# Scores and PV interleaved block by block, and half of the weight casts on VectorE, in an eight-core attention and soft-MoE layer

## The chip, the cores and the metric

The program runs on all 8 cores of one Trainium2 chip; each core does two of the 16 batch elements on its own, and nothing is exchanged. Times are device microseconds of the slowest core.

## The reference

The layer is attention, LayerNorm, a soft mixture of experts, LayerNorm. B = 16, T = C = 2048, 16 heads of 128 over 4 K/V heads, 16 experts of 128 slots, hidden size 512. Cut to what matters:

```python
q, k = rope(x @ wq), rope(x @ wk);  v = x @ wv
scores = q @ k^T / sqrt(128)
p_g = softmax(where(causal, scores, neg))            # tk <= tq
p_l = softmax(where(local, scores, neg))             # k_start <= tk <= tq - (i_blk - k_start)
att = 0.5 * (p_g @ v + p_l @ v) @ wo
x = layernorm(x + att)
x_n = l2norm(x * gamma + beta);  mu_n = l2norm(mu, 0)
logits = einsum('bnd,des->bnes', x_n, mu_n)
slot_in = einsum('bnd,bnes->besd', x_ln, softmax(logits, over e))
h = gelu(slot_in @ W1[e] + b1[e]);  slot_out = h @ W2[e] + b2[e]
out = slot_out @ softmax(logits, over e and s)
x = layernorm(x + out)
```

## The kernel before

Everything lies in one SBUF tensor, `AR`, cut into views by hand; `pb0` to `pb7` are the eight PSUM banks. A small class records instructions and waits; each engine then replays its own list in the order in which the source wrote it. `p.need(engine, token)` is a wait on the semaphore values stored under that token, and one semaphore per engine (T, S, V, Pq) counts TensorE, ScalarE, VectorE and GpSimd. All matmuls share one line (L283, `mm`), all activations L294 or L292 (`sc_act`), all loads L250 (`dma_in`, on SyncE's queue), all weight casts L275. Barriers stand between the stages.

**Weights** are f32 in memory and bf16 in the matmuls. `stream2` brings 128x2048 of them in two halves: half 0 through staging buffer `wst[0]`, half 1 through `wst[1]`, each a 512 KB load and then a cast to bf16 by GpSimd. A load waits until the cast of the buffer's last content is done; a cast waits for its load and until the target (`xTv`, `wsb[0]`, `wsb[1]`, ...) is free.

**An element** runs through these stages:
1. Load and cast xT, wk, wv; K projection with rope (`rope_evac`: L336 and L338 on ScalarE, L344, L345 and L347 on VectorE); V projection.
2. 16 heads: stream wq of the head into `wsb[0]`, Q projection in four column blocks, all through bank 6, with rope. Then four column groups g of 512 queries. Group g has key blocks j = 0 to 4g+3, the last four on the diagonal. A score matmul writes bank j % 2, an exp by ScalarE writes `ebuf[j % 8]`; on the diagonal 128 columns go through `dscr` and a mask multiply on VectorE (L506). The PV matmul adds into bank 2, and a matmul with a single column of twos (`sm_two`) adds the softmax sums into bank 4. Then the local window's four pieces go into banks 3 and 5 (masks at L542), VectorE takes the reciprocals of both sums (L576, L577), two f32 matmuls replicate them over the partitions into banks 2 and 3, and VectorE multiplies and adds (L591, L593, L596) into `oTv` and so frees bank 2.
3. wo streamed, projection, LayerNorm, per block of 128 tokens.
4. Router: per half of the tokens and per expert, `mu` streamed, squared (L730), column norms by matmul (L740 to L756), scaled (L760), 32 matmuls, exp.
5. W1, per expert: transposes, 64 `slot_in` matmuls, transposes, b1 loaded and replicated by a matmul and copied by VectorE (L879), W1 streamed in four quarters (qd) through `wsb[0]` and `wsb[1]` with four matmuls each, bias add (L899), gelu.
6. W2, per expert: transposes, b2 loaded and cast by VectorE (L929), W2 streamed in four quarters (hc) with four matmuls each, four matmuls for b2, evacuation by ScalarE.
7. Combination matmuls, LayerNorm, output.

Of the kernel before, what the change touches and what calls it, by code (L numbers as in the profile page):

```python
# [7 lines left out]

F32 = mybir.dt.float32
BF16 = mybir.dt.bfloat16  # L10
U8 = mybir.dt.uint8
AF = mybir.ActivationFunctionType
ALU = mybir.AluOpType
# [19 lines left out]
def host_constants():  # L33
    d = HD
    inv_freq = 1.0 / (10000.0 ** (np.arange(0, d, 2, dtype=np.float64) / d))
    t = np.arange(T, dtype=np.float64)
    freqs = t[:, None] * inv_freq[None, :]
    emb = np.concatenate([freqs, freqs], axis=-1)
    s4 = float(d) ** -0.25
    cs = np.stack([np.asarray((np.cos(emb).T * s4).astype(BF)),  # L40
                   np.asarray((np.sin(emb).T * s4).astype(BF))])
# [70 lines left out]
def build_program(lite=False, debug=False, phases=7, nelem=NELEM, a0stop=9, ropemode=2):  # L112
# [16 lines left out]
    d_cs = nc.dram_tensor("cs", [2, 128, T], BF16, kind="ExternalInput").ap()  # L129
# [20 lines left out]
    with st:  # L150
# [2 lines left out]
        AR = E(nc.sbuf_tensor("AR", [128, TOTAL], U8)).ap()  # L153

        def v(off, dtype, cols, rows=128):
            esz = {F32: 4, BF16: 2}[dtype]
# [75 lines left out]
        irow = v(R6 + 4352, F32, 128, rows=1)  # L232
        irow2 = v(R6 + 4864, F32, 128, rows=1)
        dumpb = v(R6, BF16, 2048)
        cosv = v(R7, BF16, 2048)
        sinv = v(R7 + 4 * KB, BF16, 2048)
        xrc = v(R7, F32, 2048)
        qsv = v(R8, BF16, 2048)
        xnc = v(R8, BF16, 2048)
# [18 lines left out]
            return p.c(sem)  # L258

        def stream2(dram_ap, dst_bf, nm):  # L260
            tk = 0
            three_d = len(dram_ap.shape) == 3
            for hf in range(2):
                sl = rr[0] % 2
                rr[0] += 1
                if three_d:
                    src = dram_ap[:, 2 * hf:2 * hf + 2, :]
                    dst_st = wst[sl].rearrange("p (a n) -> p a n", n=dram_ap.shape[2])
                else:
                    src = dram_ap[:, hf * 1024:(hf + 1) * 1024]  # L270
                    dst_st = wst[sl]
                dma_in(dst_st, src, f"wst{sl}")
                p.need("gpsimd", f"wst{sl}.rdy", nm + ".free")
                p.op("gpsimd", lambda e, d=dst_bf[:, hf * 1024:(hf + 1) * 1024], s=wst[sl]:
                     e.tensor_copy(out=d, in_=s), inc=[("Pq", 1)])  # L275
                p.mark(f"wst{sl}.free", "Pq")
                tk = p.c("Pq")
            p.set_tok(nm + ".rdy", Pq=tk)
            return tk

        def mm(out_ap, lhsT, rhs, start, stop, inc=False):
            p.op("tensor", lambda e, o=out_ap, l=lhsT, r=rhs, s=start, t=stop:
# [4 lines left out]
        def bnm(b):  # L287
            return PBN[id(b)]
# [122 lines left out]
        for el in range(nelem):  # L411
# [12 lines left out]
            for nm, dsrc, slabs in (("wk", d_wk, wkb_slab), ("wv", d_wv, wvb_slab)):  # L424
                for q in range(4):
                    ap = dsrc[q * 512:(q + 1) * 512, :].rearrange("(a p) n -> p a n", p=128)
                    stream2(ap, slabs[q], f"{nm}{q}")
                p.set_tok(nm + ".rdy", Pq=p.c("Pq"))

            if a0stop < 3:  # L430
                continue
# [29 lines left out]

            for h in (HEADS if phases >= 2 else []):
                kv = h // 4
                tq = stream2(d_wq[h], wsb[0], "wsbq")
# [17 lines left out]
                for g in range(4):  # L482
                    jmax = 4 * g + 3
                    etok = {}
                    for w0 in range(0, jmax + 1, 8):
                        wave = list(range(w0, min(w0 + 8, jmax + 1)))
                        for j in wave:
                            pp = j - 4 * g
                            c0 = max(0, pp) * 128
                            b = PB[j % 2]  # L490
                            p.need("tensor", bnm(b) + ".free")
                            if j == 0:
                                p.need("tensor", "qs.rdy")
                            mm(b.ap()[:, c0:512], kTv[kv][:, j * 128:(j + 1) * 128],
                               qsv[:, g * 512 + c0:(g + 1) * 512], True, True, inc=True)
                            tmm = p.c("T")
                            p.wait("scalar", "T", tmm)
                            p.need("scalar", f"eb{j % 8}.free")
                            vtk = 0
                            if pp >= 0:  # L500
                                ds = dscr[j % 2]
                                p.need("scalar", f"ds{j % 2}.free", "ropescr.used")
                                sdiag = sc_act(ds, b.ap()[:, c0:c0 + 128], AF.Exp)
                                p.wait("vector", "S", sdiag)
                                p.need("vector", f"eb{j % 8}.free")
                                vtk = vt_op(lambda e, j=j, c0=c0, ds=ds: e.tensor_tensor(  # L506
                                    out=ebuf[j % 8][:, c0:c0 + 128], in0=ds, in1=sm_tri,
                                    op=ALU.mult))
                                p.set_tok(f"ds{j % 2}.free", V=vtk)
                                if c0 + 128 < 512:  # L510
                                    sc_act(ebuf[j % 8][:, c0 + 128:512], b.ap()[:, c0 + 128:512],
                                           AF.Exp)
                            else:
                                sc_act(ebuf[j % 8], b.ap(), AF.Exp)
                            stk = p.c("S")
                            p.set_tok(bnm(b) + ".free",
                                      **({"S": stk, "V": vtk} if vtk else {"S": stk}))
                            etok[j] = (stk, vtk)
                        if w0 == 0:
                            p.need("tensor", "pb2.free", "pb4.free", "vt.rdy")  # L520
                        for j in wave:
                            pp = j - 4 * g
                            c0 = max(0, pp) * 128
                            stk, vtk = etok[j]
                            p.wait("tensor", "S", stk)
                            if vtk:
                                p.wait("tensor", "V", vtk)
                            mm(PB[2].ap()[:, c0:512], vtv[j][:, kv * 128:(kv + 1) * 128],
                               ebuf[j % 8][:, c0:512], j == 0, j == jmax)
                            mm(PB[4].ap()[0:1, c0:512], sm_two, ebuf[j % 8][:, c0:512],  # L530
                               j == 0, j == jmax, inc=(j == wave[-1]))
                        twave = p.c("T")
                        for j in wave:
                            p.set_tok(f"eb{j % 8}.free", T=twave)
                    eltile = {}
                    for isub in range(4):
                        i = 4 * g + isub
# [285 lines left out]
            for e_ in EXPS:  # L823
# [87 lines left out]
            for e_ in EXPS:  # L911
# [19 lines left out]
                p.need("tensor", "pb0.free", "pb1.free", "pb2.free", "pb3.free")  # L931
                for hc in range(4):
                    slw = hc % 2
                    tkw = stream2(d_w2[e_, hc * 128:(hc + 1) * 128, :], wsb[slw], f"wsbF{slw}")
                    p.wait("tensor", "Pq", tkw)
# [133 lines left out]
```

How the kernel before makes its waits and increments, by code:

```python
    def replay(self, eng_name, eng, sems):  # L100
        for ev in self.events:
            if ev[0] != eng_name:
                continue
            if ev[1] == "op":
                inst = ev[2](eng)
                for s, a in ev[3]:
                    inst.then_inc(sems[s], a)
            else:
                eng.wait_ge(sems[ev[2]], ev[3])
```

## Time and profile before

| | |
|---|---|
| median of 3 runs | 10081.34 us (10073.23 to 10084.01) |
| profiled execution, its own time | 10072.99 us |
| its span, slowest core | 10071.3 us |
| spans of the eight cores | 10031.1 to 10071.3 us |
| mean granted TensorE clock of the cores | 0.703 to 0.706 |
| busy share of TensorE, VectorE, ScalarE, GpSimd | 62%, 22%, 21%, 9% |
| read from memory, written | 556.17 MB, 83.89 MB |

The busy share is a mean over stages that differ. The granted clock is a share of TensorE's full speed: 1.00 is 2.4 GHz, 0.50 is 1.2 GHz. The chain of waits is followed back from the last instruction, each step to what released it. A row of the timeline may hold several instructions of one kind (x4); the bracket behind it says how long the engine stood idle before it and what ended that. A "DMA" step of the chain reaches from the load's issue to its landing.

### The profile page before, as it was taken

To read this page: it belongs to the slowest core of one execution; us is meant where nothing else is said; L and a number is where in the kernel's file an instruction comes from. 1 tells how busy PE (TensorE), PEld (TensorE's weight loads), DVE (VectorE), ACT (ScalarE), POOL (GpSimd) and SP (SyncE) were. 2 spreads that over 40 slices of the span, in tenths; PEclk is the share of its full clock that TensorE was granted. 3 is DMA by queue.
4 is the path that set the end of the run, shared out by engine and by line. 5 is a ranking of instruction groups with operands and counts; after the bars stand their busy time and mean duration, and the time that the engine had idled before them with its cause. 6 is when DMAs were issued, how large, how long until landed. Compare 5 with 4: busy or idle time off the path is not lost.

```text
span 10071.3 us, 77979 instructions; the slowest of 8 cores (10031.1 to 10071.3 us)
## 1 busy us (share of the span) xinstructions
PE 6232.7 (62%) x21410; PEld 2238.1 (22%) x21410; DVE 2250.9 (22%) x3807; ACT 2132.5 (21%) x4678; POOL 943.1 (9%) x868
## 2 busy tenths in 40 slices
PE   4666666666466666744746666666665666667457
PEld 2111111111122222311311111111111222222113
DVE  0332333333142210000213233333331421100002
ACT  1212211121133322211212122112211333222112
POOL 2000000000101112232020000000001011121320
PEclk9666666666687777755976666666666877777568
DMA  4000000000232223344230000000002322233442
GB/s 113 9 9 5 8 9 9 5 9 0 97 137 81 67 84 111 107 152 149 113 121 9 9 5 9 9 9 5 9 1 93 139 82 67 84 114 104 159 151 113
DMA packets 195246, 645.11 MB, mean 64 GB/s; under 512 B 18127, under 2 KB 18128, under 8 KB 178424
## 3 DMA queue, kind: packets, MB, share of 16 engines
q1 hardware_dynamic: 181016, 556.24, 17.2%
q10 hardware_dynamic: 13824, 83.89, 2.0%
q8 instruction: 202, 3.31, 0.1%
q14 instruction: 204, 1.67, 0.1%
HBM read 556.17 MB, written 83.89 MB: 64 GB/s over the span
## 4 chain that ended last, share of the span: by engine, by line
PE 46%; DMA 17%; DVE 15%; ACT 10%; issue 7%; POOL 3%; ACTq 0%; DVEq 0%; SPq 0%; POOLq 0%
PE pb L283 46%; DMA AR<-W 7%; ACT AR L294 7%; DVE AR L576 4%; DVE AR L577 4%; POOL AR L275 3%; DMA AR<-x 2%; DMA AR<-xT 2%; DMA AR<-wo 2%; DMA AR<-x1sp 1%; ACT AR L292 1%; DMA x1sp<-AR 1%; DMA out<-AR 1%; DVE AR L344 1%; DVE AR L979 1%
## 5 line engine op out<-in xcount | busy, mean ns | idle before, releaser
L283 PE MATMUL pb<-AR 128*128 128x512 bf16 (+7 forms) x21410 | 6232.7, 431 | 3806.7 <-DVE AR L577 908.9
L283 PEld LDWEIGHTS pb<-AR 128*128 128x128 bf16 (+2 forms) x21410 | 2238.1, 113 | 7800.8 <-issue 6663.0
L294 ACT ACTIVATE AR<-pb 128x128 bf16<-128x128 f32 (+3 forms) x3360 | 1151.2, 422 | 3368.8 <-PE pb L283 3341.4
L275 POOL CAST AR<-AR 128x1024 bf16<-128x1024 f32 x864 | 942.9, 1099 | 8813.3 <-PE pb L283 5031.3
L576 DVE RECIPROCAL AR<-pb 1x512 f32<-1x512 f32 x128 | 428.2, 3345 | 604.4 <-PE pb L283 604.4
L577 DVE RECIPROCAL AR<-pb 1x512 f32<-1x512 f32 x128 | 420.0, 3282 | 0.0
L344 DVE TENSOR_TENSOR AR<-pb,AR 128x512 bf16<-128x512 f32 x160 | 110.7, 692 | 1350.1 <-ACT AR L338 1350.1
L336 ACT ACTIVATE AR<-pb 64x512 bf16<-64x512 f32 x160 | 95.2, 595 | 1460.6 <-PE pb L283 1451.4
L292 ACT ACTIVATE AR<-AR 128x2048 bf16<-128x2048 f32 x96 | 183.5, 1912 | 1030.9 <-DVE AR L663 492.1
L294 ACT ACTIVATE AR<-AR 128x1 f32<-128x1 f32 (+4 forms) x288 | 257.7, 895 | 568.7 <-DVE AR L899 432.6
L506 DVE TENSOR_TENSOR AR<-AR 128x128 bf16<-128x128 bf16 x512 | 115.2, 225 | 1099.8 <-ACT AR L294 1073.0
L879 DVE CAST AR<-pb 128x512 bf16<-128x512 f32 x32 | 22.1, 692 | 906.4 <-PE pb L283 906.4
L292 ACT ACT_TABLE_LOAD x64 | 82.1, 1283 | 670.9 <-PE pb L283 670.9
L591 DVE TENSOR_TENSOR AR<-AR,pb 128x512 bf16<-128x512 bf16 x128 | 88.1, 688 | 512.8 <-PE pb L283 512.8
L929 DVE CAST AR<-AR 1x2048 bf16<-1x2048 f32 x32 | 38.9, 1215 | 706.5 <-PE pb L283 697.5
L294 ACT ACTIVATE AR<-pb,AR 128x512 bf16<-128x512 f32 x128 | 77.7, 690 | 523.5 <-PE pb L283 523.5
L979 DVE SCALAR_TENSOR_TENSOR AR<-pb,AR 128x512 f32<-128x512 f32 x128 | 88.5, 748 | 422.6 <-DMA AR<-x1sp 304.3
L740 DVE COPY AR<-pb 1x128 f32<-1x128 f32 x64 | 17.8, 278 | 624.1 <-PE pb L283 624.1
L730 DVE TENSOR_TENSOR AR<-AR 128x2048 bf16<-128x2048 bf16 x64 | 78.0, 1218 | 184.7 <-POOL AR L275 184.7
L542 DVE TENSOR_TENSOR AR<-AR 128x128 bf16<-128x128 bf16 x448 | 101.0, 225 | 44.2 <-DVE AR L542 4.4
L292 ACT ACTIVATE AR<-pb,AR 128x512 bf16<-128x512 f32 x128 | 88.3, 690 | 90.3 <-PE pb L283 89.5
L656 DVE SCALAR_TENSOR_TENSOR AR<-pb,AR 128x512 f32<-128x512 f32 x128 | 80.8, 687 | 116.2 <-DMA AR<-x 86.1
(42 smaller groups left out, 951.5 us busy)
## 6 DMA issues: line engine op xcount, KB each, us to landing
AR<-W SPq DMA_DIRECT2D x512, 512.0 KB, 4.4
AR<-mu_r SPq DMA_DIRECT2D x128, 512.0 KB, 4.6
AR<-xT SPq DMA_DIRECT2D x64, 512.0 KB, 4.7
AR<-wq_r SPq DMA_DIRECT2D x64, 512.0 KB, 4.4
AR<-wo SPq DMA_DIRECT2D x64, 512.0 KB, 4.7
AR<-x SPq DMA_DIRECT2D x32, 1024.0 KB, 5.4
x1sp<-AR ACTq DMA_DIRECT2D x32, 1024.0 KB, 3.9
AR<-xlnsp SPq DMA_DIRECT2D x64, 512.0 KB, 4.9
```

The costliest lines, as they stand in the source:

```text
L275: e.tensor_copy(out=d, in_=s), inc=[("Pq", 1)])
L283: e.matmul(out=o, lhsT=l, rhs=r, start=s, stop=t),
L292: (e.activation(out=o, in_=i, func=f, bias=bi, scale=sc, accum_out=a) if a is not None else e.activation(out=o, in_=i, func=f, bias=bi, sc ...
L294: e.activation(out=o, in_=i, func=f, bias=bi, scale=sc)),
L336: p.op("scalar", lambda e: e.activation(out=rope_rot[0:64, :], in_=bap[64:128, :], func=AF.Copy, bias=0.0, scale=-1.0))
L344: vt_op(lambda e: e.tensor_tensor(out=rope_t1, in0=bap, in1=cseg, op=ALU.mult), inc=False)
L506: vtk = vt_op(lambda e, j=j, c0=c0, ds=ds: e.tensor_tensor(out=ebuf[j % 8][:, c0:c0 + 128], in0=ds, in1=sm_tri, op=ALU.mult))
L542: vtk = vt_op(lambda e, i=i, isub=isub: e.tensor_tensor(out=elscr[isub], in0=ebuf[(i - 1) % 8][:, isub * 128:(isub + 1) * 128], in1=sm_tri ...
L576: vt_op(lambda e: e.reciprocal(out=rrow[0], in_=PB[4].ap()[0:1, :]), inc=False)
L577: vrec = vt_op(lambda e: e.reciprocal(out=rrow[1], in_=PB[5].ap()[0:1, :]))
L591: vt_op(lambda e: e.tensor_tensor(out=ogbv, in0=ogbv, in1=PB[2].ap(), op=ALU.mult), inc=False)
L979: vy2 = vt_op(lambda e, dg=dg, grp=grp, n_=n_: e.scalar_tensor_tensor(out=xrc[:, dg * 512:(dg + 1) * 512], in0=grp[dg].ap(), scalar=sm_rsi ...
```

## The change

In the heads, the wave of up to eight score matmuls followed by their PV matmuls is gone: the score matmul of key block j is followed at once by the PV and sum matmuls of j-1, and those of the last block come at the end. Each sum matmul now signals. The wait for banks 2 and 4 stands ahead of the first score matmul of a group, where it stood behind the first wave. `stream2` gives half 0 of each slab to GpSimd and half 1 to VectorE. The tables of cosine and sine are f16 instead of bf16.

```diff
-        cosv = v(R7, BF16, 2048)
-        sinv = v(R7 + 4 * KB, BF16, 2048)
+        cosv = v(R7, F16, 2048)
+        sinv = v(R7 + 4 * KB, F16, 2048)
...
         def stream2(dram_ap, dst_bf, nm):
-            tk = 0
             three_d = len(dram_ap.shape) == 3
+            toks = {}
             for hf in range(2):
                 sl = rr[0] % 2
+                ceng = "gpsimd" if sl == 0 else "vector"
+                csem = OWN[ceng]
                 rr[0] += 1
...
                 dma_in(dst_st, src, f"wst{sl}")
-                p.need("gpsimd", f"wst{sl}.rdy", nm + ".free")
-                p.op("gpsimd", lambda e, d=dst_bf[:, hf * 1024:(hf + 1) * 1024], s=wst[sl]:
-                     e.tensor_copy(out=d, in_=s), inc=[("Pq", 1)])
-                p.mark(f"wst{sl}.free", "Pq")
-                tk = p.c("Pq")
-            p.set_tok(nm + ".rdy", Pq=tk)
-            return tk
+                p.need(ceng, f"wst{sl}.rdy", nm + ".free")
+                p.op(ceng, lambda e, d=dst_bf[:, hf * 1024:(hf + 1) * 1024], s=wst[sl]:
+                     e.tensor_copy(out=d, in_=s), inc=[(csem, 1)])
+                p.mark(f"wst{sl}.free", csem)
+                toks[csem] = p.c(csem)
+            p.set_tok(nm + ".rdy", **toks)
+            return toks
...
                 for g in range(4):
                     jmax = 4 * g + 3
                     etok = {}
-                    for w0 in range(0, jmax + 1, 8):
-                        wave = list(range(w0, min(w0 + 8, jmax + 1)))
-                        for j in wave:
...
-                        if w0 == 0:
-                            p.need("tensor", "pb2.free", "pb4.free", "vt.rdy")
-                        for j in wave:
-                            pp = j - 4 * g
-                            c0 = max(0, pp) * 128
-                            stk, vtk = etok[j]
-                            p.wait("tensor", "S", stk)
-                            if vtk:
-                                p.wait("tensor", "V", vtk)
-                            mm(PB[2].ap()[:, c0:512], vtv[j][:, kv * 128:(kv + 1) * 128],
-                               ebuf[j % 8][:, c0:512], j == 0, j == jmax)
-                            mm(PB[4].ap()[0:1, c0:512], sm_two, ebuf[j % 8][:, c0:512],
-                               j == 0, j == jmax, inc=(j == wave[-1]))
-                        twave = p.c("T")
-                        for j in wave:
-                            p.set_tok(f"eb{j % 8}.free", T=twave)
+                    p.need("tensor", "pb2.free", "pb4.free", "vt.rdy")
+
+                    def emit_pv(j, g=g, kv=kv):
+                        pp = j - 4 * g
+                        c0 = max(0, pp) * 128
+                        stk, vtk = etok[j]
+                        p.wait("tensor", "S", stk)
+                        if vtk:
+                            p.wait("tensor", "V", vtk)
+                        mm(PB[2].ap()[:, c0:512], vtv[j][:, kv * 128:(kv + 1) * 128],
+                           ebuf[j % 8][:, c0:512], j == 0, j == jmax)
+                        mm(PB[4].ap()[0:1, c0:512], sm_two, ebuf[j % 8][:, c0:512],
+                           j == 0, j == jmax, inc=True)
+                        p.set_tok(f"eb{j % 8}.free", T=p.c("T"))
+
+                    for j in range(jmax + 1):
...
+                        mm(b.ap()[:, c0:512], kTv[kv][:, j * 128:(j + 1) * 128],
+                           qsv[:, g * 512 + c0:(g + 1) * 512], True, True, inc=True)
+                        tmm = p.c("T")
+                        if j >= 1:
+                            emit_pv(j - 1)
...
+                        etok[j] = (stk, vtk)
+                    emit_pv(jmax)
...
-                    tkw = stream2(ap, wsb[slw], f"wsbF{slw}")
-                    p.wait("tensor", "Pq", tkw)
+                    stream2(ap, wsb[slw], f"wsbF{slw}")
+                    p.need("tensor", f"wsbF{slw}.rdy")
```

The exps and masks between are the same instructions in the same order on ScalarE and VectorE. The last four lines stand in the W1 loop, and likewise in the W2 loop.

## Rows read from the trace of the kernel before

**Rows 1.** The page's chain that ended last, by line, share of the span.
```profile
PE pb L283 46%; DMA AR<-W 7%; ACT AR L294 7%; DVE AR L576 4%; DVE AR L577 4%; POOL AR L275 3%; DMA AR<-x 2%; DMA AR<-xT 2%; DMA AR<-wo 2%; DMA AR<-x1sp 1%; ACT AR L292 1%; DMA x1sp<-AR 1%; DMA out<-AR 1%; DVE AR L344 1%; DVE AR L979 1%
```

**Rows 2.** Chain of waits, a head's g = 1 to 3: start us, us, what.
```profile
732.97 4.30 PE pb L283 x5
...
750.63 3.35 DVE AR L576
...
757.33 4.30 PE pb L283 x5
...
780.11 3.35 DVE AR L576
...
786.81 4.30 PE pb L283 x5
...
815.76 3.35 DVE AR L576
```

**Rows 3.** The same chain, inside a head's g = 3.
```profile
792.73 0.61 ACT AR L294
793.47 0.60 PE pb L283
...
805.49 0.39 PE pb L283
```

**Rows 4.** Windows in that g: start:end, length, busy us (instructions), clock, DMA share, GB/s.
```profile
797.00:799.00 2.00, 2.00 (x4) 0.27 (x4) 0.00 (x0) 0.00 (x0) 0.00 (x0) 0.50 0.00 0
...
801.00:803.00 2.00, 2.00 (x8) 0.59 (x8) 0.00 (x0) 0.00 (x0) 0.00 (x0) 1.00 0.00 0
...
813.00:815.00 2.00, 2.00 (x14) 1.07 (x13) 0.00 (x0) 0.00 (x0) 0.00 (x0) 1.00 0.00 0
...
822.50:826.30 3.80, 3.71 (x4) 1.10 (x4) 0.00 (x0) 0.00 (x0) 0.00 (x0) 0.50 0.00 0
```

**Rows 5.** Timeline, VectorE behind a replication: start us, us, engine, line, operation.
```profile
736.82 0.69 DVE L591 TENSOR_TENSOR AR<-AR,pb 128x512 bf16<-128x512 bf16 x1 [4.00 <-PE pb L283]
...
738.21 0.43 DVE L596 TENSOR_TENSOR AR<-AR 128x512 bf16<-128x512 bf16 x1
```

**Rows 6.** Groups by line and shape: busy us, mean ns, idle before by releaser.
```profile
L275 POOL CAST AR<-AR 128x1024 bf16<-128x1024 f32 x864 | 942.9, 1099 | 8813.3 <-PE pb L283 5031.3 <-DMA AR<-mu_r 927.9 <-DMA AR<-W 926.9
...
L294 ACT ACTIVATE AR<-pb 128x384 bf16<-128x384 f32 x128 | 62.3, 487 | 0.0
...
L929 DVE CAST AR<-AR 1x2048 bf16<-1x2048 f32 x32 | 38.9, 1215 | 706.5 <-PE pb L283 697.5 <-DMA AR<-W 5.4 <-DMA AR<-b 3.6
```

**Rows 7.** Timeline, K projection while wv still loads.
```profile
144.50 7.07 PE L283 MATMUL pb<-AR 128*128 128x512 bf16 x32 [1.13 <-DVE AR L347]
...
150.21 1.27 POOL L275 CAST AR<-AR 128x1024 bf16<-128x1024 f32 x1 [1.34 <-DMA AR<-wv]
150.68 1.07 DVE L347 TENSOR_TENSOR AR<-AR 128x512 bf16<-128x512 bf16 x1
```

**Rows 8.** Timeline, router: the column norm's copy.
```profile
3084.34 0.28 DVE L740 COPY AR<-pb 1x128 f32<-1x128 f32 x1 [8.66 <-PE pb L283]
```

**Rows 9.** Timeline, an expert's W1 part.
```profile
3812.14 0.69 DVE L879 CAST AR<-pb 128x512 bf16<-128x512 f32 x1 [26.16 <-PE pb L283]
...
3822.43 2.72 PE L283 MATMUL pb<-AR 128*128 128x512 bf16 x12 [5.21 <-POOL AR L275]
```

**Rows 10.** Chain of waits, W1 stage: loads on it, first and last of eight.
```profile
3777.11 4.67 DMA AR<-W
...
3855.65 5.11 DMA AR<-W
...
3937.53 4.14 DMA AR<-W
...
4054.82 4.67 DMA AR<-W
```

**Rows 11.** Chain of waits, W2 stage: one load of some sixty.
```profile
4438.36 4.96 DMA AR<-W
```

More of the change, by code:

```diff
@@ L10 @@
 BF16 = mybir.dt.bfloat16
+F16 = mybir.dt.float16
 U8 = mybir.dt.uint8
@@ L39, in host_constants @@
     s4 = float(d) ** -0.25
-    cs = np.stack([np.asarray((np.cos(emb).T * s4).astype(BF)),
-                   np.asarray((np.sin(emb).T * s4).astype(BF))])
+    cs = np.stack([np.asarray((np.cos(emb).T * s4).astype(np.float16)),
+                   np.asarray((np.sin(emb).T * s4).astype(np.float16))])
     tri = (np.arange(128)[:, None] <= np.arange(128)[None, :]).astype(BF)
@@ L128, in build_program @@
     d_scale = nc.dram_tensor("scale", [1, 1], F32, kind="ExternalInput").ap()
-    d_cs = nc.dram_tensor("cs", [2, 128, T], BF16, kind="ExternalInput").ap()
+    d_cs = nc.dram_tensor("cs", [2, 128, T], F16, kind="ExternalInput").ap()
     d_tri = nc.dram_tensor("tri", [128, 128], BF16, kind="ExternalInput").ap()
@@ L155, in v @@
         def v(off, dtype, cols, rows=128):
-            esz = {F32: 4, BF16: 2}[dtype]
+            esz = {F32: 4, BF16: 2, F16: 2}[dtype]
             assert off + cols * esz <= TOTAL, (off, cols)
@@ L427, in build_program @@
                     stream2(ap, slabs[q], f"{nm}{q}")
-                p.set_tok(nm + ".rdy", Pq=p.c("Pq"))
+                p.set_tok(nm + ".rdy", Pq=p.c("Pq"), V=p.c("V"))
             if a0stop < 3:
@@ L463, in build_program @@
                 kv = h // 4
-                tq = stream2(d_wq[h], wsb[0], "wsbq")
+                stream2(d_wq[h], wsb[0], "wsbq")
                 for tg in range(4):
@@ L484, in build_program @@
                     etok = {}
-                    for w0 in range(0, jmax + 1, 8):
-                        wave = list(range(w0, min(w0 + 8, jmax + 1)))
-                        for j in wave:
-                            pp = j - 4 * g
-                            c0 = max(0, pp) * 128
[L490 to L518, printed above, removed]
-                        if w0 == 0:
-                            p.need("tensor", "pb2.free", "pb4.free", "vt.rdy")
-                        for j in wave:
-                            pp = j - 4 * g
-                            c0 = max(0, pp) * 128
-                            stk, vtk = etok[j]
-                            p.wait("tensor", "S", stk)
-                            if vtk:
-                                p.wait("tensor", "V", vtk)
-                            mm(PB[2].ap()[:, c0:512], vtv[j][:, kv * 128:(kv + 1) * 128],
-                               ebuf[j % 8][:, c0:512], j == 0, j == jmax)
-                            mm(PB[4].ap()[0:1, c0:512], sm_two, ebuf[j % 8][:, c0:512],
-                               j == 0, j == jmax, inc=(j == wave[-1]))
-                        twave = p.c("T")
-                        for j in wave:
-                            p.set_tok(f"eb{j % 8}.free", T=twave)
@@ new lines, in build_program @@
+                    for j in range(jmax + 1):
+                        pp = j - 4 * g
+                        c0 = max(0, pp) * 128
+                        b = PB[j % 2]
+                        p.need("tensor", bnm(b) + ".free")
+                        if j == 0:
+                            p.need("tensor", "qs.rdy")
+                        mm(b.ap()[:, c0:512], kTv[kv][:, j * 128:(j + 1) * 128],
[3 more added lines that the diff above has]
+                            emit_pv(j - 1)
+                        p.wait("scalar", "T", tmm)
+                        p.need("scalar", f"eb{j % 8}.free")
+                        vtk = 0
+                        if pp >= 0:
+                            ds = dscr[j % 2]
+                            p.need("scalar", f"ds{j % 2}.free", "ropescr.used")
+                            sdiag = sc_act(ds, b.ap()[:, c0:c0 + 128], AF.Exp)
+                            p.wait("vector", "S", sdiag)
+                            p.need("vector", f"eb{j % 8}.free")
+                            vtk = vt_op(lambda e, j=j, c0=c0, ds=ds: e.tensor_tensor(
+                                out=ebuf[j % 8][:, c0:c0 + 128], in0=ds, in1=sm_tri,
+                                op=ALU.mult))
+                            p.set_tok(f"ds{j % 2}.free", V=vtk)
+                            if c0 + 128 < 512:
+                                sc_act(ebuf[j % 8][:, c0 + 128:512], b.ap()[:, c0 + 128:512],
+                                       AF.Exp)
+                        else:
+                            sc_act(ebuf[j % 8], b.ap(), AF.Exp)
+                        stk = p.c("S")
+                        p.set_tok(bnm(b) + ".free",
+                                  **({"S": stk, "V": vtk} if vtk else {"S": stk}))
+                        etok[j] = (stk, vtk)
@@ L933, in build_program @@
                     slw = hc % 2
-                    tkw = stream2(d_w2[e_, hc * 128:(hc + 1) * 128, :], wsb[slw], f"wsbF{slw}")
-                    p.wait("tensor", "Pq", tkw)
+                    stream2(d_w2[e_, hc * 128:(hc + 1) * 128, :], wsb[slw], f"wsbF{slw}")
+                    p.need("tensor", f"wsbF{slw}.rdy")
                     if hc == 0:
```

## The prediction

> **What bounds the kernel now.** I read the cores and the slices first (all eight cores within 0.4%, so one core's trace will do), then the chain of waits by line [rows 1]: TensorE's matmuls are 46% of what sets the end, the weight DMAs of W1 and W2 7%, the two reciprocals of the softmax sums 8%. No engine is full, so the question is in each stage which wait ends last. The stages of an element, from the windows and the timeline: load and K/V (to 250 us), 16 heads of about 146 us each, wo and LayerNorm, the router over `mu`, W1 (16 experts of about 40 us) and W2 (16 of about 25 us); then the same again. In the heads, TensorE stands still for both reciprocals, 2 x 3.35 us, after every column group g. In the W1 stage it is TensorE plus a short stall on the weight stream; in W2 the stream itself.
>
> **The change has three parts.** I take them one by one, against the profiled execution's 10,073.0 us (span 10,071.3 us; the median of the runs, 10,081.3, is 8 us above it, inside their spread of 11).
>
> *Interleaving scores and PV.* Before, a wave is up to eight score matmuls, then eight pairs (PV and sum). After, the pair of j-1 stands behind the score matmul of j. What a key block j costs before and after:
> - At the low clock the score wave is a loop of matmul, exp and two hand-overs of 0.13 or 0.14 over two banks: 0.60 + 0.14 + 0.61 + 0.13 = 1.48 us for two j [rows 3], about 0.7 per j. A PV or sum matmul takes 2.00/4 = 0.5 us (797 to 799 us in [rows 4]), so a pair is 1.0. Before: 1.7 per j. After, the exp hides behind the pair: three matmuls, 1.5 per j.
> - At the full clock a matmul of the pair takes 2.00/8 = 0.25 (801 to 803 us), the score loop 0.39 + 0.14 + 0.61 + 0.13 = 1.27 for two j: 1.15 per j before. After, the pair of j-1 must end before the score matmul of j+1, whose exp must end before its own pair: 0.51 + 1.27 = 1.78 us for two j, so 0.89 per j, TensorE busy 0.75 of it.
>
> The clock is at its low level (0.50) after each reciprocal stall and rose in the old PV waves some 4 to 5.5 us after they began, between 799 and 801 us in the g = 3 shown [rows 4]. I let it rise 4.8 us after the first pair. The first pair waits 0.74 + 0.74 = 1.48 us for the first exp. Then 3.2 key blocks at 1.5, the others at 0.89. The tail is exposed: from the pair of the last full block on, four diagonal blocks about 0.9 apart, because ScalarE runs two exps for each (0.49 us for 384 columns [rows 6], and one for the 128 on the diagonal) and VectorE masks the latter; 3.4 us to the last pair, 0.3 for it, 12 local matmuls at 2.00/14 = 0.14 and the latencies, 2.2: 5.9 us together.
>
> But the wait for banks 2 and 4 moves from behind the first wave to before the first score matmul. Today TensorE starts g+1's scores as soon as the two replicating matmuls are done, while VectorE still normalises: 736.82 to 738.64 [rows 5]. After, TensorE waits for that, 2.15 us with latencies, for g = 1, 2, 3.
>
> From the end of the replication to the next reciprocal, before [rows 2] (the x5 rows hold 3.7 us of replication and the first score matmul):
> - g = 1: 736.7 to 750.6, 13.95 us. After: 2.15 + 1.48 + 3 x 1.5 + 5.9 = 14.05. Nothing.
> - g = 2: 761.0 to 780.1, 19.1. After: 2.15 + 1.48 + 4.8 + 3.8 x 0.89 + 5.9 = 17.75. Gains 1.35.
> - g = 3: 790.5 to 815.76, 25.25. After: 2.15 + 1.48 + 4.8 + 7.8 x 0.89 + 5.9 = 21.25. Gains 4.0.
> - g = 0 has four diagonal blocks and no such wait: I count it as even.
>
> That is 5.3 us a head, 32 heads: -170 us.
>
> *Half of the casts on VectorE.* The price of one: a 1x2048 cast from f32 took 1.215 us there; halved beyond a fixed 0.15 that is 0.68 us for 1024 columns, against 1.10 on GpSimd [rows 6]. The duration is not what matters; VectorE is in order, and a cast now stands between other work.
> - Heads. The cast of head h+1's wq sits behind head h's last normalisation. The Q projection, which started at once after the replication, waits 2.15 + 0.68 = 2.85 us. 30 head boundaries: +85 us.
> - Load. The ropes of K stand behind all casts of wv on VectorE. By 153 us four ropes are done today and TensorE has begun its second pair of blocks at 144.5 [rows 7]; after, the first rope runs at 153.7. Two blocks at 3.5 us, 3.2 us of start and a cold start again: +12 us, two elements: +24.
> - Router. VectorE stands idle for 8.66 us before it takes each column norm [rows 8], so 0.68 us disappears there. Without that cover it would be 64 x 0.68 = 44 us.
> - W1. Here lies most of the cost. Today GpSimd casts ahead: while TensorE does the 64 `slot_in` matmuls, two of the four weight quarters lie in `wsb` and both halves of the third in staging. From VectorE's b1 copy (3812.14) to the last quarter's matmuls (3822.43) it takes 10.3 us [rows 9]. After, the first VectorE cast of the expert stands behind that b1 copy, which waits for TensorE's b1 matmul, behind `slot_in`. So staging buffer 1 is held until then, and SyncE's queue, in order, holds the later loads too. Casts: 3812.9 to 3813.5 for quarter 0, then three rounds of load, cast and two hand-overs of 0.1, one behind another. The loads of this stage took 4.14 to 5.11 us, 4.65 in the mean of the eight on the chain from 3777 to 4055 us [rows 10]: 4.65 + 0.68 + 0.22 = 5.55. The last quarter starts at 3813.5 + 16.65 + 0.14 = 3830.3, which is 7.9 us later. 32 experts: +253 us. With 4.14 us loads it is 6.4 each, +204; with 5.11 it is 9.3, +297.
> - W2, wo and xT, wk, wv. The stream sets the pace, a loop per staging buffer of load 4.96 and cast 1.05 plus hand-overs, 6.1 us [rows 11]. Buffer 1's loop loses 0.37 us, buffer 0's does not, and the two go in turn through one queue: 0. If both went at the faster pace's mean, 208 pairs x 0.37 = 77 us less. In W2 VectorE's b2 cast waits for the previous expert's last matmul, some 4.3 us after the last cast, and ends at 5.6 us, when the next half lands anyway (4.96 and hand-overs): no new stall, at worst 0.7 us x 32 = +22.
>
> *f16 for cos and sin.* The load is the same size. The one rope multiply that reads sin from SBUF mixes f16 and bf16. No row shows such a mix; the nearest are 0.42 us, an add of two bf16 operands of that width, and 0.69 us for a multiply with an f32 operand [rows 5]. I take 0.42, as both types have two bytes, so 0; the other end is 160 x 0.27 = +43 us. The Trainium skill (VectorE: DVE Perf Modes, "What auto-detection actually checks") asks only that every tensor be 16-bit and of step one; by it this part is 0, and no row of this kernel shows it for a mix.
>
> Sum: -170 + 85 + 24 + 253 = +192, so 10,265 us.
>
> **The rivals.**
> - *GpSimd and VectorE casts get in each other's way.* In the K stage a GpSimd cast that overlapped a rope add took 1.27 instead of 1.04 us, and the add 1.07 instead of 0.42 [rows 7]: one waited for the other. In W1 a VectorE cast and the next GpSimd cast now become ready nearly together, three times per expert. If VectorE always loses, 3 x 1.04 x 32 = +100: 10,365. Against it: the load for VectorE's half is issued first, so its cast should start first. The Trainium skill (SBUF — State Buffer, "SBUF: two separate sides") calls the ports that the two share an exclusive lock for a whole instruction; by it every such coincidence costs what is left of the other's cast, up to the same sum. The trace agrees with the lock in that one pair. Chance 0.14.
> - *The interleaved stretch runs at full clock much sooner (faster).* All g at 0.89 per j from the start would give g = 1, 2, 3 in 12.2, 15.8 and 19.3 us, that is 11 us per head and some 2 more in g = 0, so 13 instead of 5.3: -246, and 10,019. It decides from 6.0 us more per head than in my sum. For it: the stretch is dense from the first pair on. Against: after the reciprocals the replication, as dense, ran at 0.50 throughout (822.5 to 826.3 us in [rows 4]), and the wait of 2.15 us is new. 0.08.
> - *The W1 stall stays hidden (faster).* If the casts could still run ahead, or loads landed so fast alone that three rounds fit in 10 us (3.2 us each with cast), the +253 falls away: 10,012. It becomes faster than before from 1.9 us per expert downward. The order of VectorE's instructions speaks against it. 0.06.
> - *The clock does not rise in the interleaved heads.* Then g = 2 and 3 cost 21 and 27 us, some 4 us per head lost instead of 5.3 gained: 10,565. Against: those stretches are denser than the old waves, where it rose. 0.05.
> - The forecast itself: 0.67.
>
> **How the numbers follow.** The likeliest is 10,265. Its own range is 10,190 to 10,345: W1's loads from 4.14 to 5.11 us (-49, +44), the clock's rise in the heads 1.5 us earlier or later (-20, +30). For eight in ten I take in part of the cast loop's gain and of an early clock below (10,110) and the lock and the f16 end above (10,375). Within 0.2% (20 us, about what a measurement of this kernel can tell from no change) the sum would have to be off by 172 us or more: 0.03. Faster 0.12, out of the second and third rival less what of them ends near zero; slower 0.85.
>
> **What would show it.** In the changed trace: W1 periods of about 47 us instead of 40, with VectorE casts 5.5 us apart behind each b1 copy and TensorE waiting for VectorE's cast; head periods of about 144 instead of 146; TensorE waiting some 2 us for the normalisation's add before each g, and for a VectorE cast before each Q projection; a g = 3 of some 21 us with clock 1.00 after the first 6; W2 periods still near 25. I am wrong if W1 periods stay at 40, or if heads fall by more than 6 us.

## The result, and the profile after

The changed kernel took 10288.45 us in the median of 8 runs (10271.37 to 10311.09) against 10082.07 of 8 runs of the kernel before: ratio 1.0207 (1.0194 to 1.0219), 2.1% slower, some 206 us. The forecast was 10,265. Medians here and below are of all runs of a kernel; the ratios leave out the few runs in which one die took over 1% longer at a lower granted clock.

In the changed kernel's profiled execution cores 4 to 7 end at up to 10336.6 us and spent 788 to 883 us of that at a granted clock of 0.81, by the clock records of the trace; cores 0 to 3 took 10245.8 to 10276.6 with 169 to 227 us of it, the kernel before on all cores 10031.1 to 10071.3 with at most 143. So I read core 1 of both kernels where nothing else is said. Lines moved by three: matmuls are L286, activations L297, casts L278, the reciprocals L579 and L580.

The page's chain that ended last: by engine before, then by engine and by line after.

```profile
PE 46%; DMA 17%; DVE 15%; ACT 10%; issue 7%; POOL 3%; ACTq 0%; DVEq 0%; SPq 0%; POOLq 0%
...
PE 45%; DVE 20%; DMA 17%; ACT 8%; issue 7%; DVEq 1%; ACTq 0%; SPq 0%
PE pb L286 45%; DMA AR<-W 8%; ACT AR L297 5%; DVE AR L579 4%; DVE AR L580 4%; DVE AR L278 2%; DMA AR<-xT 1%; DMA AR<-wo 1%; DMA AR<-x 1%; DMA AR<-x1sp 1%; ACT AR L295 1%; DMA out<-AR 1%; DMA x1sp<-AR 1%; DVE AR L347 1%; DVE AR L982 1%
```

VectorE's share of the chain rose from 15% to 20%, and its casts (L278) are on it with 2%; GpSimd's 3% [rows 1] have left it.

How long the parts took, counted from the timeline's starts over one whole core per kernel. The g columns run from the start of the first normalisation multiply behind one replication to the next reciprocal, mean of 32; a head from last normalisation to last normalisation, mean of 30; W1 and W2 are periods of an expert, mean of 30. All in us.

| kernel, core | g = 1 | g = 2 | g = 3 | head | W1 | W2 |
|---|---|---|---|---|---|---|
| before, 1 | 14.05 | 18.88 | 24.82 | 145.57 | 39.30 | 24.23 |
| changed, 1 | 15.16 | 19.33 | 23.26 | 147.31 | 45.13 | 22.82 |
| interleaving only, 0 | 15.42 | 19.19 | 23.18 | 144.74 | 39.30 | 23.83 |
| casts only, 5 | 14.26 | 18.71 | 24.50 | 147.64 | 45.12 | 23.18 |
| W1 casts only, 0 | 13.98 | 18.90 | 25.09 | 146.15 | 45.07 | 24.15 |
| W2 casts only, 1 | 14.07 | 18.87 | 24.94 | 145.81 | 38.97 | 23.00 |
| wait last, 0 | 14.92 | 18.71 | 22.37 | 143.32 | 40.50 | 24.07 |
| late wait, 0 | 13.59 | 17.31 | 21.01 | 140.06 | 39.14 | 24.39 |
| b1 on ScalarE, 0 | 15.18 | 19.29 | 23.35 | 147.15 | 39.26 | 22.85 |
| lag of two, 0 | 12.44 | 15.64 | 18.76 | 132.00 | 40.55 | 24.30 |
| lag of two, casts, 1 | 12.51 | 15.47 | 18.89 | 132.32 | 40.04 | 22.66 |

Changed against before, on core 1: heads 32 x 1.74 = +56, W1 32 x 5.83 = +187, W2 32 x -1.41 = -45, together +198 of the 206.

**Heads.** The chain of waits of core 1, g = 1 to 3 of one head (start us, us, what), as in [rows 2]; these x4 rows hold the replication alone:

```profile
620.90 3.76 PE pb L286 x4
...
639.42 3.35 DVE AR L579
...
646.13 3.76 PE pb L286 x4
...
669.30 3.35 DVE AR L579
...
676.00 3.76 PE pb L286 x4
...
703.46 3.35 DVE AR L579
```

From 679.76, where the replication ends, to 703.46 is 23.7 us for g = 3; 21.25 was forecast, 25.25 it was [rows 2]. The same chain at that start:

```profile
681.25 0.43 DVE AR L599
681.68 0.77 issue
682.45 0.60 PE pb L286
...
683.93 7.99 PE pb L286 x18
...
693.08 1.85 PE pb L286 x6
...
694.98 1.85 PE pb L286 x6
```

The normalisation's add ends at 681.68, and TensorE begins only after 0.77 us of "issue", where its start behind the reciprocals takes 0.14. The first score matmul starts 2.7 us after the replication, not 2.15. Further on, six matmuls (two key blocks) take 1.85 us and a hand-over of 0.05: 0.95 per key block, 0.89 forecast. The single starts in the trace say where the difference lies: from 693.08 on, the two matmuls of a pair and the next score matmul start 0.306, 0.309 and 0.227 us apart, so a pair takes 0.62 us and not the 0.51 that I had read out of the windows of [rows 4]. A window counts every matmul that touches it, and eight of them in 2 us are not 0.25 us each: the starts in that same wave are 0.31 us apart. The windows of that g (start:end, length, busy us of TensorE, its weight loads, VectorE, ScalarE and GpSimd, then the granted clock, the share of the DMA engines and GB/s):

```profile
688.00:690.00 2.00, 2.00 (x5) 0.26 (x5) 0.00 (x0) 0.60 (x1) 0.00 (x0) 0.50 0.00 0
690.00:692.00 2.00, 2.00 (x8) 0.54 (x6) 0.00 (x0) 1.19 (x2) 0.00 (x0) 0.97 0.00 0
...
694.00:696.00 2.00, 1.95 (x8) 0.54 (x6) 0.00 (x0) 1.19 (x2) 0.00 (x0) 1.00 0.00 0
```

The clock rose at 690, 6 us after the first pair at 683.93, with TensorE busy without a gap in between.

**Head boundary.** The chain between the last replication of a head and the next Q projection:

```profile
715.41 0.06 DVE AR L599
...
715.75 0.69 DVE AR L278
716.45 0.24 issue
716.69 5.66 PE pb L286 x16
```

The cast stands exactly where the prediction put it, behind the normalisation's add, and the Q projection behind the cast.

**Load.** Timeline of core 1, the last cast of wv and the next K matmuls (the bracket is the idle time before and what ended it):

```profile
141.06 0.69 DVE L278 CAST AR<-AR 128x1024 bf16<-128x1024 f32 x1 [4.51 <-DMA AR<-wv]
...
143.71 8.87 PE L286 MATMUL pb<-AR 128*128 128x512 bf16 x32 [11.10 <-DVE AR L350]
```

TensorE stood still for 11.10 us between its second and third block of K, because the first rope waited for the casts; before, that gap was 1.60 us on core 1 (1.13 in [rows 7]). But the two first K blocks of core 1 begin earlier, before and after:

```profile
131.69 9.03 PE L283 MATMUL pb<-AR 128*128 128x512 bf16 x32 [124.93 <-issue]
...
124.23 8.38 PE L286 MATMUL pb<-AR 128*128 128x512 bf16 x32 [117.17 <-POOL AR L278]
```

The stream of xT and wk, with two engines casting, was done 7.5 us sooner. So the third block starts at 143.71 instead of 142.32; in the mean of the eight cores it is 2.0 us later (144.1 against 142.0).

**W1.** Timeline of core 1, one expert: b1 copy, VectorE's four casts, and the last quarter's matmuls:

```profile
4051.51 0.69 DVE L882 CAST AR<-pb 128x512 bf16<-128x512 f32 x1 [27.81 <-PE pb L286]
4052.11 0.68 DVE L278 CAST AR<-AR 128x1024 bf16<-128x1024 f32 x1
...
4056.76 0.69 DVE L278 CAST AR<-AR 128x1024 bf16<-128x1024 f32 x1 [3.96 <-DMA AR<-W]
...
4061.40 0.69 DVE L278 CAST AR<-AR 128x1024 bf16<-128x1024 f32 x1 [3.95 <-DMA AR<-W]
...
4066.80 0.69 DVE L278 CAST AR<-AR 128x1024 bf16<-128x1024 f32 x1 [4.71 <-DMA AR<-W]
...
4067.75 2.72 PE L286 MATMUL pb<-AR 128*128 128x512 bf16 x12 [3.54 <-DVE AR L278]
```

From the b1 copy to the last quarter it takes 16.2 us; before it was 10.3 [rows 9]. Each cast waits for a load that was issued only when the cast before it had freed the staging buffer: at 4052.87, 4057.53 and 4062.17, landing 3.73, 3.71 and 4.47 us later.

**W2.** Timeline of core 1, casts in turn on GpSimd and VectorE:

```profile
4600.36 1.04 POOL L278 CAST AR<-AR 128x1024 bf16<-128x1024 f32 x1 [4.80 <-PE pb L286]
...
4602.94 0.69 DVE L278 CAST AR<-AR 128x1024 bf16<-128x1024 f32 x1 [4.71 <-DMA AR<-W]
...
4606.00 1.04 POOL L278 CAST AR<-AR 128x1024 bf16<-128x1024 f32 x1 [4.60 <-DMA AR<-W]
...
4608.73 0.69 DVE L278 CAST AR<-AR 128x1024 bf16<-128x1024 f32 x1 [5.10 <-DMA AR<-W]
```

The casts of one buffer start 5.64 us (GpSimd) and 5.79 us (VectorE) apart, where the loop of load and cast took 6.1 us before [rows 11]. The loads of this stage landed after 4.5 us in the median, 4.7 before (core 1).

**Prices.** Groups by line and shape (busy us, mean ns | idle before, releaser):

```profile
L278 POOL CAST AR<-AR 128x1024 bf16<-128x1024 f32 x432 | 467.9, 1083 | 9467.8 <-PE pb L286 4549.7 <-DMA AR<-W 1929.0 <-DVE AR L763 841.8
...
L278 DVE CAST AR<-AR 128x1024 bf16<-128x1024 f32 x432 | 298.1, 690 | 1451.3 <-DMA AR<-W 868.0 <-DMA AR<-xT 168.8 <-DMA AR<-wo 161.0
...
L733 DVE TENSOR_TENSOR AR<-AR 128x2048 bf16<-128x2048 bf16 x64 | 109.9, 1716 | 11.7 <-DVE AR L278 11.3 <-PE pb L286 0.2
...
L348 DVE TENSOR_TENSOR AR<-AR 128x512 bf16<-128x512 bf16 x160 | 66.8, 418 | 0.0
```

A cast on VectorE costs 0.69 us (0.68 forecast). L348 is the rope's multiply with the f16 table: 0.418 us, no slower than with bf16 (0.432 on core 1 before). L733, the square of `mu`, went from 1.218 to 1.716 us.

### The profile page after: what moved, and what is told of

It reads as the page before. It is cut to its first block, busy times and chain, and to the rows that moved or that the text cites. A ratio compares the mean times of both kernels' runs of the same rounds, so it can differ in the third digit from the quotient of the medians.

```text
span 10336.6 us, 78525 instructions; the slowest of 8 cores (10245.8 to 10336.6 us)
## 1 busy us (share of the span) xinstructions
PE 6202.8 (60%) x21410; PEld 2240.4 (22%) x21410; DVE 2572.2 (25%) x4239; ACT 2175.8 (21%) x4678; POOL 468.2 (5%) x436
## 4 chain that ended last, share of the span: by engine, by line
PE 45%; DVE 20%; DMA 17%; ACT 8%; issue 7%; DVEq 1%; ACTq 0%; SPq 0%
PE pb L286 45%; DMA AR<-W 8%; ACT AR L297 5%; DVE AR L579 4%; DVE AR L580 4%; DVE AR L278 2%; DMA AR<-xT 1%; DMA AR<-wo 1%; DMA AR<-x 1%; DMA AR<-x1sp 1%; ACT AR L295 1%; DMA out<-AR 1%; DMA x1sp<-AR 1%; DVE AR L347 1%; DVE AR L982 1%
## 5 line engine op out<-in xcount | busy, mean ns | idle before, releaser
L286 PE MATMUL pb<-AR 128*128 128x512 bf16 (+6 forms) x21410 | 6202.8, 433 | 4100.4 <-DVE AR L580 908.5
L286 PEld LDWEIGHTS pb<-AR 128*128 128x128 bf16 (+2 forms) x21410 | 2240.4, 114 | 8062.3 <-issue 7163.7
L297 ACT ACTIVATE AR<-pb 128x128 bf16<-128x128 f32 (+3 forms) x3360 | 1195.9, 420 | 3305.5 <-PE pb L286 3251.8
L278 POOL CAST AR<-AR 128x1024 bf16<-128x1024 f32 x432 | 468.0, 1083 | 9548.2 <-PE pb L286 4578.8
L278 DVE CAST AR<-AR 128x1024 bf16<-128x1024 f32 x432 | 298.6, 691 | 1449.3 <-DMA AR<-W 874.0
L579 DVE RECIPROCAL AR<-pb 1x512 f32<-1x512 f32 x128 | 428.2, 3345 | 244.5 <-PE pb L286 244.5
L580 DVE RECIPROCAL AR<-pb 1x512 f32<-1x512 f32 x128 | 420.1, 3282 | 0.0
L297 ACT ACTIVATE AR<-AR 128x1 f32<-128x1 f32 (+4 forms) x288 | 257.1, 893 | 749.7 <-DVE AR L902 612.1
L297 ACT ACTIVATE AR<-pb,AR 128x512 bf16<-128x512 f32 x128 | 77.5, 688 | 541.8 <-PE pb L286 541.8
L733 DVE TENSOR_TENSOR AR<-AR 128x2048 bf16<-128x2048 bf16 x64 | 109.9, 1717 | 11.6 <-DVE AR L278 11.4
```

The costliest lines, as they stand in the source:

```text
L278: e.tensor_copy(out=d, in_=s), inc=[(csem, 1)])
L286: e.matmul(out=o, lhsT=l, rhs=r, start=s, stop=t),
L297: e.activation(out=o, in_=i, func=f, bias=bi, scale=sc)),
L579: vt_op(lambda e: e.reciprocal(out=rrow[0], in_=PB[4].ap()[0:1, :]), inc=False)
L580: vrec = vt_op(lambda e: e.reciprocal(out=rrow[1], in_=PB[5].ap()[0:1, :]))
L733: vsq = vt_op(lambda e, slm=slm: e.tensor_tensor(out=musq, in0=wsb[slm], in1=wsb[slm], op=ALU.mult))
```

## The experiments

The chips of the first two sets (the first four experiments, the next four) scattered more than the first measurement (runs of the kernel before 10051 to 10200 us), so intervals are wider. The first four put one part at a time into the kernel before.

**The interleaving alone.** Edit: the heads of the changed kernel in the kernel before.

> The kernel before with the interleaved heads alone; all casts on GpSimd, tables bf16. The prediction's sum gave 5.3 us less per head: 10082 - 170 = 9912 us. The changed kernel's trace says that the groups g = 1, 2, 3 went +1.1, +0.4, -1.5 us, so nothing per head: 10082 within 20 us. If 9912 comes, the loss in the heads belongs to the casts and not to the interleaving.

Measured: 10070.15 us (10 runs), ratio 0.9985 (0.9953 to 1.0018). Nothing to be told from no change; the groups went +1.4, +0.3 and -1.6 us. So the heads' forecast gain of 170 us was wrong, and the casts are not what took it away. The head periods do say that something was gained: 144.0 to 144.8 us on the eight cores against 145.4 to 146.2 before, in the mean 1.2 us per head or some 40 us in all. On cores 4 to 7 of the traced execution W1 periods of 40.4 to 40.8 us (39.0 to 39.5 before) take the same amount back, and these cores stood at the granted clock of 0.81 for 8 to 11 us per expert, the kernel before for none.

**The casts alone.** Edit: `stream2` of the changed kernel in the kernel before.

> The kernel before with half 1 of every slab cast by VectorE; heads in waves, tables bf16. If the parts add up and the interleaving is worth nothing: the whole +206, so about 10288 us. By the prediction's sum (85 + 24 + 253): 10444. The rival that the two parts work against each other in the heads would show as a result far from the changed kernel's time less that of the interleaving alone.

Measured: 10351.64 us (4 runs), ratio 1.0283 (1.0247 to 1.0320), some 285 us. The two parts (-0.15% and +2.83%) add up to the whole change's +2.07% only with both at the lower ends of their intervals; heads +2.1 us, W1 +5.8 us and W2 -1.1 us on core 5 explain some 220 us. The traced execution itself is explained: in the mean of its eight cores it is 235 us longer than that of the kernel before, and heads (+1.9), W1 (+6.3) and W2 (-1.1) make 228 of them. It took 10323.75 us; the median lies above it because two of the four runs took 10376 and 10377 us, with the cores of one die at a mean granted clock of 0.68, where the traced execution had 0.70. Why those two were slower isn't shown, as they have no trace.

**VectorE's casts in W1 only.** Edits here and in the next: a flag for `stream2`.

```diff
-        def stream2(dram_ap, dst_bf, nm):
+        def stream2(dram_ap, dst_bf, nm, split=False):
...
+                ceng = "vector" if split and sl == 1 else "gpsimd"
```

> The kernel before with VectorE's casts in the W1 stage only. The prediction: +7.9 us per expert, +253, 10335 us. By the changed kernel's trace, periods of 45.3 instead of 39.2 us: +6.1 per expert, +195, 10277. If the stall in W1 were a result of something else (a clock that the other parts lower), under +60.

Measured: 10292.81 us (4 runs), ratio 1.0221 (1.0195 to 1.0248); the period is 45.07 us. W1 alone makes the kernel as slow as the whole change does.

**VectorE's casts in W2 only.**

> The kernel before with VectorE's casts in the W2 stage only. The prediction counted 0 (10082). By the changed kernel's trace, periods of 22.85 instead of 24.05 us: -1.2 per expert, -38, 10044. If the shorter W2 periods were owed to less load on memory from other cores at that moment, 0.

Measured: 10069.66 us (10 runs), ratio 0.9985 (0.9960 to 1.0010). By the time alone this is open; the trace has 23.00 us per expert against 24.23, and over all eight cores of every traced kernel the period lies between 22.6 and 23.4 us with VectorE's casts in W2, and between 23.8 and 24.7 without. So the gain is real and small.

**The wait behind two score matmuls.** With casts and tables as before:

```diff
-                    p.need("tensor", "pb2.free", "pb4.free", "vt.rdy")
...
+                        if j == 1:
+                            p.need("tensor", "pb2.free", "pb4.free", "vt.rdy")
                         if j >= 1:
                             emit_pv(j - 1)
```

> The kernel before with interleaved heads only, and the wait for banks 2 and 4 ahead of the first PV pair instead of ahead of the first score matmul. Two score matmuls and their exps then run beside the normalisation. In the changed kernel the first pair starts 2.75 + 1.48 = 4.2 us after the replication; here about 2.7. Saves 1.5 us x 96 = 144 against the interleaving alone (ratio 0.9985): ratio 0.984, 9925 us. If the place of the wait cost nothing (the rival: the exps are what the first pair waits for), ratio 0.998.

Measured: 9941.26 us (4 runs), ratio 0.9813 (0.9746 to 0.9880). As expected: each g is 1.8 to 2.2 us shorter than with the interleaving alone. The chain of waits, from the normalisation's add to the reciprocal of a g = 3:

```profile
630.61 0.44 DVE AR L596
631.04 0.45 issue
631.50 5.33 PE pb L283 x12
...
650.79 3.35 DVE AR L576
```

The first pair follows the add by 0.45 us: it is the normalisation that it waits for, no longer an exp.

**The b1 copy on ScalarE.** The changed kernel whole, but

```diff
-                p.wait("vector", "T", trb)
+                p.wait("scalar", "T", trb)
...
-                vbr1 = vt_op(lambda e: e.tensor_copy(out=b1rv, in_=PB[6].ap()))
+                vbr1 = sc_act(b1rv, PB[6].ap(), AF.Copy)
```

> The changed kernel whole, but the b1 copy in front of the W1 casts runs on ScalarE, so that VectorE's casts of an expert no longer stand behind TensorE's b1 matmul. The casts stay on VectorE. If the order on VectorE's queue makes the stall (my theory): W1 periods back to 39 or less, -6 us x 32 = -195, ratio to the kernel before 1.001. If a cast on VectorE beside one on GpSimd is what costs (the shared port), the periods stay at 45 and the ratio at 1.021.

Measured: 10192.55 us (10 runs), ratio 1.0032 (0.9985 to 1.0080); W1 period 39.26 us. Timeline of one expert, from the copy, now on ScalarE, to the last quarter:

```profile
4003.02 0.60 ACT L297 ACTIVATE AR<-pb 128x512 bf16<-128x512 f32 x1 [1.65 <-PE pb L286]
...
4004.80 0.69 DVE L278 CAST AR<-AR 128x1024 bf16<-128x1024 f32 x1 [20.21 <-PE pb L286]
4004.82 1.56 POOL L278 CAST AR<-AR 128x1024 bf16<-128x1024 f32 x1 [22.26 <-PE pb L286]
...
4012.52 2.72 PE L286 MATMUL pb<-AR 128*128 128x512 bf16 x12 [4.75 <-DVE AR L278]
```

9.5 us instead of 16.2, with the same casts on the same engine. Here the casts of the two engines do meet: GpSimd's, starting 0.02 us behind VectorE's, takes 1.56 instead of 1.04. That costs half a microsecond, not six. So the stall was the place in VectorE's queue.

**A lag of two.** On top of the late wait:

```diff
-                        b = PB[j % 2]
+                        b = PB[(0, 1, 7)[j % 3]]
...
-                        if j >= 1:
-                            emit_pv(j - 1)
+                        if j >= 2:
+                            emit_pv(j - 2)
```

> As the kernel with the late wait, but the pair of key block j-2 stands behind the score matmul of j, with a third score bank (bank 7). At the full clock a key block should cost three matmuls, 0.75 us, instead of 0.95, and part of the diagonal's tail is hidden: some 5 us per head less, -160, so ratio 0.968, 9765 us. If the chain score, exp, pair was not what set the pace at the full clock, no change against the late wait: 0.984.

Measured: 9710.01 us (5 runs), ratio 0.9543 (0.9466 to 0.9619), more than forecast. Exps of neighbouring key blocks at full clock, from the timeline of ScalarE:

```profile
756.75 0.60 ACT L294 ACTIVATE AR<-pb 128x512 bf16<-128x512 f32 x1 [0.25 <-PE pb L283]
757.59 0.60 ACT L294 ACTIVATE AR<-pb 128x512 bf16<-128x512 f32 x1 [0.25 <-PE pb L283]
```

0.84 us apart, not 0.75, but 0.95 with a lag of one. TensorE has no gap left there: the three matmuls of a key block start 0.31, 0.31 and 0.23 us apart, which is 0.84; the larger two are those between a weight of 128 columns and the one-column weight of the sum. The g's are 1.2, 1.7 and 2.3 us shorter than with the late wait. The head fell by 8.1 us where I had 5: also g = 0 is 1 us shorter (8.47 against 9.42), and so is the Q projection's part.

**The lag of two, with VectorE's casts in xT, wo and W2.**

> The lag of two, and VectorE's casts only where its queue has nothing in front of them that waits long: xT, wo and W2. W2 -1.1 us per expert (-35), wo -3 us per element, xT up to -5 per element: 50 us less than the lag of two alone, ratio 0.963. If the gain in W2 was an accident of the other parts, no difference.

Measured: 9700.79 us (4 runs, 9658.44 to 9732.27), against 10115.74 of the kernel before on that chip. A ratio would leave out two of the four runs; the other two, 9658.44 and 9671.20 us, are at 0.955 of it, without an interval. It can't be told from the lag of two alone by its time; the W2 period is 22.66 us. Both beat the kernel before by over 4%.

**The late wait listed last.** The interleaving with its wait where the change has it, but

```diff
-                            p.need("tensor", "qs.rdy")
+                            p.need("tensor", "qs.rdy", "vt.rdy", "pb4.free", "pb2.free")
```

> The kernel before with interleaved heads, the wait for banks 2 and 4 ahead of the first score matmul as in the changed kernel, but last among that matmul's waits; in the changed kernel it is the first of them. There TensorE starts 0.77 us after the normalisation's add has ended, where other waits take 0.14. If the waits listed behind the late one cost that (one after another on TensorE's queue), the gap falls to 0.2 or less and g = 1 to 3 get 0.55 us shorter each: 14.8, 18.7, 22.6 us between the replication and the reciprocal, against 15.4, 19.2, 23.2 with the interleaving alone. If it is the price of any wait on VectorE after a long idle time, the gap stays at 0.77.

Measured: 10048.05 us beside 10107.69, one run of each, so only the trace is read. The chain of waits, as at 681.25 above:

```profile
724.86 0.43 DVE AR L594
725.29 0.14 issue
725.43 0.60 PE pb L283
```

0.14 us instead of 0.77. The groups are 0.5, 0.5 and 0.8 us shorter. The waits behind the one that ends last are gone through one by one, on TensorE's queue, after it has ended.

## Why the prediction came out as it did

The sign and the range were right, and so was the main cause, W1. That the total came within 23 us is luck: the heads with their boundary were forecast at -85 us and came out at +56, 141 us too low, while W1 and W2 together were forecast 111 us too high and the load some 20. These errors cancelled.

- **The groups of the heads: -170 forecast, nothing measured** (the interleaving alone, 0.9985; g = 1 to 3 together 57.75 us before and 57.75 changed). The mechanism was as written: low clock first, one and a half microseconds per key block, then a chain of two. Four sizes were off, all the same way: the start 2.7 us instead of 2.15 because of the 0.6 us of waits behind the last one; the clock's rise 6 us after the first pair, not 4.8; 0.95 us per key block, not 0.89, because a pair takes 0.62 us and not 0.51, and 0.62 + 1.27 = 1.89 us for two key blocks is what the chain of waits shows (1.85 + 0.05); and the tail from the pair of the last full block on, 703.46 - 696.87 = 6.6 us, not 5.9. From the first pair to that one it took 696.87 - 683.93 = 12.9 us, not 11.7. Together 0.55 + 1.2 + 0.7 = 2.45 us, which makes 23.7 of 21.25 for g = 3 of that head.
- **The moved wait** was rightly seen as a cost, and it is a dear one: taking it behind two score matmuls shortened the head from 144.74 to 140.06 us, 32 x 4.68 = 150 us where 144 were expected. The ratios, 0.9813 against 0.9985 on another chip, say the same within their intervals.
- **The head boundary: +85 forecast.** Between the interleaving alone and the whole change heads became 2.6 us longer, 30 x 2.6 = +77; with the casts alone 2.1 us, +62. Its place is shown by the chain; the cast cost 0.69 and 0.24 us to its reader.
- **Load: +24 forecast.** TensorE's gap of 11.10 us is there, but K starts 7.4 us earlier in the mean of the cores, since the stream became faster; the third K block is then 2 us later. The forecast had put the gain of the stream at nothing.
- **Router: 0.** Right: from column norm to column norm it takes 16.9 to 17.0 us on all cores of both kernels, though the square of `mu` grew by 0.5 us, since that is hidden as well.
- **W1: +253 forecast, 187 measured on core 1.** The mechanism, shown by undoing the order alone, is as forecast: three rounds of load and cast behind the b1 copy. The mis-sized term is the load. Between casts at 4052.11, 4056.76, 4061.40 and 4066.80 lie 14.7 us, not 16.65: loads with hand-overs took 3.96, 3.95 and 4.71 us of waiting where I had 4.87. I had taken their duration, 4.65 us, from the eight loads on the chain of waits, and those are the late ones: the median of all W1 loads in the kernel before is 3.4 us (core 7), in the changed kernel 4.1 (core 1).
- **W2: 0 forecast, -45 measured** (-1.2 us per expert with W2 alone). I had argued that buffer 0's loop, 6.1 us, keeps the pace. It didn't: both buffers' casts come 5.6 to 5.8 us apart, the pace of the faster loop (6.1 - 0.37 = 5.7). This was my lower bound for that part, 208 pairs x 0.37 = 77 us for all streams; W2 has 128 of the pairs, which makes 47. Of the other pairs, 20 per element stand before K, which makes 7.4 us, and K starts that much earlier.
- **f16: 0.** Right, 0.418 us. By the rule of the Trainium skill that I had cited (VectorE: DVE Perf Modes, "What auto-detection actually checks") it should be so for a mix of the two types, and the trace agrees.
- **The rival of the two cast engines in each other's way** exists (L733 at 1.716 instead of 1.218 us; 1.56 instead of 1.04 in the timeline above) but is worth little: 39.26 us per expert with both engines casting. The exclusive lock of the Trainium skill (SBUF — State Buffer, "SBUF: two separate sides") fits these rows; it never stood on the path for long.
- **The rival of an early clock** did not come: the clock rose later than forecast, not earlier.

The W1 periods of 40.0 to 40.6 us in three of the kernels with faster heads go with the clock and not with the heads. In all kernels without the stall, cores that spent nothing at a granted clock of 0.81 in W1 have periods of 38.6 to 39.6 us, and cores that spent 5 to 11 us per expert there have 39.6 to 40.8, also within one execution (b1 on ScalarE: cores 0 to 3 at 38.9 to 39.3, cores 4 to 7 at 40.2 to 40.6). The 5.8 us of the stall are free of it: core 1 of the changed kernel spent nothing at 0.81 in W1. What stays open is why two of the four runs of the casts alone were 50 us longer than its traced execution, and what decides which cores stand at 0.81 and when.

## What to carry to other kernels

An instruction moved to another in-order engine pays for what stands in front of it there, not for its own duration: ask which instruction it is queued behind, what that one waits for, and which buffer stays occupied meanwhile. If several waits precede an instruction, put the one that ends last at the end. When scores and their consumer are interleaved, keep one more block in flight than the dependency needs, and let the first ones run before the bank they will be added into is free.

## What I had not expected of the hardware

The V projection is dense on all cores. The window 200 to 250 us of the changed kernel (core 6, columns as above):

```profile
200.00:250.00 50.00, 50.00 (x192) 20.76 (x191) 2.05 (x4) 7.74 (x13) 0.00 (x0) 0.81 0.03 11
```

The same window of the kernel before, core 7 and then core 2:

```profile
200.00:250.00 50.00, 50.00 (x234) 22.64 (x232) 0.00 (x0) 8.79 (x15) 0.00 (x0) 1.00 0.00 1
...
200.00:250.00 50.00, 49.65 (x188) 20.71 (x191) 0.00 (x0) 7.00 (x12) 0.00 (x0) 0.81 0.00 1
```

TensorE is busy for nearly all of the 50 us in each, at a granted clock of 0.81 or of 1.00. In this window cores 0, 1, 6 and 7 of the changed kernel stand at 0.81 and its cores 2 to 5 at 1.00; in the kernel before it is cores 2 and 3 alone, with the casts alone no core, with b1 on ScalarE cores 4 and 5. So it falls on either kernel, and in every trace the cores at 0.81 in this window are two neighbours (0 and 1, 2 and 3, 4 and 5, or 6 and 7), never one of them alone. The Trainium skill (TensorE: Matmul & The Clock Gate, "Seeing it yourself") speaks of a limit at 13/16 = 0.81 that takes the whole die once three of its cores run dense matmuls. The traces agree with the value and not with the rest: with all four cores of a die busy, two stood at 0.81 and two at 1.00, and with the casts alone none did. A block of 16 matmuls takes 50/192 x 16 = 4.2 us in the one and 50/234 x 16 = 3.4 in the other; over the 32 blocks of K and V that is up to 24 us per element. In the kernel before, the first reciprocal stands at 307 and 310 us on cores 2 and 3 and between 284 and 292 on the others.
